# Set-up in two blocks with seven groups of gathers under the second, and one-hot rows by four scalar comparisons

### What is the reference?

```python
# layer 0, per edge (src, dst), heads H = 8 of O = 16
xl = (x @ W_l + b_l).reshape(-1, H, O)
xr = (x @ W_r + b_r).reshape(-1, H, O)
ee = (edge_attr @ W_e).reshape(-1, H, O)
m = leaky_relu(xl[src] + xr[dst] + ee, 0.2)
logits = einsum('eho,ho->eh', m, att)
exl = exp(logits - segment_max(logits, dst)[dst])
alpha = exl / (segment_sum(exl, dst)[dst] + 1e-16)
out = segment_sum(xl[src] * alpha[:, :, None], dst)
...
# layer 1, per edge
h = gelu(gelu(edge_scalar_attr @ W_mlp1 / sqrt(8)) @ W_mlp2 / sqrt(64))
w00, w01, w10, w11 = h @ Wp_00, h @ Wp_01, h @ Wp_10, h @ Wp_11
e0, e1 = feat0[src], feat1[src]
out0_a = w00 * e0 * ea0
out0_b = w11 * sum(e1 * ea1[:, None, :], -1) / sqrt(3)
out1_a = (w01 * e0)[:, :, None] * ea1[:, None, :]
out1_b = w10[:, :, None] * e1 * ea0[:, :, None]
n0, n1 = segment_sum(...out0..., dst), segment_sum(...out1..., dst)
```

### Which lines change?

The two projections are made one after the other, in two blocks. The first makes and stores `xl` alone. The second makes `xr` (its bias comes by a matmul with a row of ones), splits it out of PSUM, and prepares the small tables, while GpSimd gathers the rows of the first seven groups. The ring of gathered rows, its indices and their semaphores now belong to a `Ring` that lives through set-up and attention. Loads for later phases are waited for at the end of attention, the scaling of the convolution's weights moves to `update_nodes`, the accumulator is cleared in the set-up, and the set-up's semaphores are cleared later. In `convolution` the one-hot rows of a group come from four comparisons with a per-partition scalar, in place of one comparison of two broadcast tensors.

```diff
+EARLY = 7
+LATER = 11
+
+
+class Ring:
+
+
+    def __init__(self, nc, ctx, q):
+        self.q = q
+        self.idx = ctx.enter_context(nc.sbuf_tensor("ring_idx", [P, 2, B * TG], I32))
+        self.rows = ctx.enter_context(nc.sbuf_tensor("ring_rows", [P, SPAN, TG, D], F32))
+        self.idx_loaded = [ctx.enter_context(nc.semaphore(f"ring_idx_loaded{b}")) for b in range(2)]
+        self.gathered = [ctx.enter_context(nc.semaphore(f"ring_gathered{b}")) for b in range(SPAN)]
+        self.pool_turn = ctx.enter_context(nc.semaphore("ring_pool_turn"))
+        self.later_loaded = ctx.enter_context(nc.semaphore("ring_later_loaded"))
+
+    def load(self, eng, s, first, n):
+
+        eng.dma_start(self.idx[:, s.slot(2), 0:n * TG], self.q["src_tiles"][:, bass.ds(first.index(TG), n * TG)]).then_inc(self.idx_loaded[s.slot(2)], 16)
+
+    def gather(self, pool, k):
+
+        s, j, _ = place(k)
+        b = k.slot(SPAN)
+        if j == 0:
+            pool.wait_ge(self.idx_loaded[s.slot(2)], s.uses(2, 16))
+            pool.sem_inc(self.pool_turn, 1)
+        for t in range(TG):
+            pool.indirect_dma_start(self.rows[:, b, t, :], None, self.q["xl"][:, :],
+                                    bass.IndirectOffsetOnAxis(ap=self.idx[:, s.slot(2), j * TG + t:j * TG + t + 1], axis=0)
+                                    ).then_inc(self.gathered[b], 16)
+
+
...
+        with nc.Block() as block:
+            @block.sync
+            def _(sp):
+                sp.dma_start(sb["W_l"][:, :], q["L0_gnn_W_l"]).then_inc(weights_loaded, 16)
+                for c, loaded in enumerate(x_loaded):
+                    cols = slice(CHUNKS[c] * BN, CHUNKS[c + 1] * BN)
+                    sp.dma_start(sb["xT"][:, cols], q["xT"][:, cols]).then_inc(loaded, 16)
+                    if c == 0:
+                        sp.dma_start(sb["b_l"][:, :], in_each("L0_gnn_b_l")).then_inc(weights_loaded, 16)
+                for n in range(BATCHES):
+                    sp.wait_ge(rows_ready, n + 1)
+                    sp.dma_start(nodes("xl", n), rows[:, n % SLOTS, :, :]).then_inc(xl_stored[n % SLOTS], 16)
+                for b in range(SLOTS):
+                    sp.wait_ge(xl_stored[b], 16 * len(range(b, BATCHES, SLOTS)))
+
+            @block.tensor
+            def _(pe):
+                pe.wait_ge(weights_loaded, 32)
+                for n in range(BATCHES):
+                    if n in CHUNKS:
+                        pe.wait_ge(x_loaded[CHUNKS.index(n)], 16)
+                    at_least(pe, rows_ready, n - 7)
+                    for t in range(NB):
+                        last = nc.tensor.matmul(proj[:, n % 8, t * D:(t + 1) * D], sb["xT"][:, (n * NB + t) * P:(n * NB + t + 1) * P], sb["W_l"][:, :], start=True, stop=True)
+                    last.then_inc(xl_projected, 1)
+
+            @block.scalar
+            def _(act):
+                act.dma_start(lines[:, :], q["dst_lines"]).then_inc(lines_loaded, 16)
+                act.dma_start(group_base[:, :], q["group_base"]).then_inc(lines_loaded, 16)
+                ring.load(act, Step(0), Step(0), SIZES[0])
+                ring.load(act, Step(1), Step(SIZES[0]), SIZES[1])
+                for to, of in consts:
+                    act.dma_start(to, of).then_inc(consts_loaded, 16)
+
+            @block.gpsimd
+            def _(pool):
...
+            @block.vector
+            def _(dve):
+                dve.memset(last_limit[:, :], -BIG).then_inc(limits_ready, 1)
+                dve.memset(same[:, :, :], 0.0)
+                dve.memset(sb["minus_half"][:, :], -0.5)
+                dve.memset(sb["one"][:, :], 1.0)
+                dve.memset(ones_row[:, :], 1.0)
+                dve.memset(acc[:, :, :, :], 0.0)
+                dve.wait_ge(masks, 7)
+                dve.tensor_copy(sb["iota"][:, :], iota_i[:, :])
+                dve.tensor_copy(sb["row"][:, :], p_i[:, :])
+                dve.wait_ge(lines_loaded, 32)
+                dve.tensor_tensor(rel_lines[:, 0, :, :], ends, bc(group_base[:, :], 2, P), ALU.subtract).then_inc(rel_ready, 1)
+                dve.wait_ge(weights_loaded, 32)
+                for n in range(BATCHES):
+                    dve.wait_ge(xl_projected, n + 1)
+                    at_least(dve, xl_stored[n % SLOTS], n // SLOTS * 16)
+                    nc.vector.tensor_tensor(rows[:, n % SLOTS, :, :], proj[:, n % 8, :].rearrange("p (t f) -> p t f", f=D), bc(sb["b_l"][:, :], 1, NB), ALU.add).then_inc(rows_ready, 1)
+                dve.tensor_tensor(limit_sb[:, :], lines[:, 1:], lines[:, 0:TL * P], ALU.is_equal).then_inc(chain, 1)
+                dve.wait_ge(chain, 1)
+                dve.tensor_scalar(limit_sb[:, :], limit_sb[:, :], 2 * BIG, -BIG, ALU.mult, ALU.add).then_inc(limits_ready, 1)
+
+        with nc.Block() as block:
+            @block.sync
+            def _(sp):
+                for nth, table in enumerate(("rel_group", "rel_tile")):
+                    sp.wait_ge(rel_ready, nth + 1)
+                    sp.dma_start(q[table].rearrange("(p t e) -> p t e", p=LINES, e=P), rel_lines[:, nth, :, :]).then_inc(rel_stored, 16)
+                sp.wait_ge(limits_ready, 2)
+                sp.dma_start(q["limit"][0:E_PAD].rearrange("(p n) -> p n", p=LINES), limit_sb[:, :]).then_inc(limits_stored, 16)
+                sp.dma_start(q["limit"][E_PAD:E_PAD + 1].rearrange("(a n) -> a n", a=1), last_limit[:, :]).then_inc(limits_stored, 16)
+                for n in range(BATCHES):
+                    sp.wait_ge(parts_ready, n + 1)
+                    sp.dma_start(nodes("xr_parts", n), parts[:, n % SLOTS, :, :, :].rearrange("p t c f -> p t (c f)")).then_inc(parts_stored[n % SLOTS], 16)
+                for to, of in later:
+                    sp.dma_start(to, of).then_inc(ring.later_loaded, 16)
+                for b in range(SLOTS):
+                    sp.wait_ge(parts_stored[b], 16 * len(range(b, BATCHES, SLOTS)))
+                sp.wait_ge(limits_stored, 32)
+                sp.wait_ge(rel_stored, 32)
+
+            @block.gpsimd
+            def _(pool):
+                for k in range(EARLY):
+                    ring.gather(pool, Step(k))
+
+            @block.tensor
+            def _(pe):
+                pe.wait_ge(consts_loaded, 16 * len(consts))
+                for n in range(BATCHES):
+                    at_least(pe, parts_ready, n - 7)
+                    nc.tensor.matmul(proj[:, n % 8, :], ones_row[:, :], b_r_row[:, :], start=True, stop=False)
+                    for t in range(NB):
+                        last = nc.tensor.matmul(proj[:, n % 8, t * D:(t + 1) * D], sb["xT"][:, (n * NB + t) * P:(n * NB + t + 1) * P], sb["W_r"][:, :], start=False, stop=t == NB - 1)
+                    last.then_inc(xr_projected, 1)
+
+            @block.scalar
+            def _(act):
+                for n in range(BATCHES + 1):
+                    if n < BATCHES:
+                        act.wait_ge(xr_projected, n + 1)
+                        at_least(act, parts_stored[n % SLOTS], n // SLOTS * 16)
+                        nc.scalar.activation(parts[:, n % SLOTS, :, 0, :], proj[:, n % 8, :].rearrange("p (t f) -> p t f", f=D), ACT.Copy).then_inc(high_ready, 1)
+                    if n:
+                        g = n - 1
+                        act.wait_ge(rest_ready, g + 1)
+                        nc.scalar.activation(parts[:, g % SLOTS, :, 1, :], proj[:, g % 8, :].rearrange("p (t f) -> p t f", f=D), ACT.Copy).then_inc(mid_ready, 1)
+
+            @block.vector
+            def _(dve):
+                dve.tensor_tensor(rel_lines[:, 1, :, :], ends, ends[:, :, 0:1].broadcast_to([LINES, TL, P]), ALU.subtract).then_inc(rel_ready, 1)
+                for n in range(BATCHES + 1):
+                    if n < BATCHES:
+                        here = proj[:, n % 8, :].rearrange("p (t f) -> p t f", f=D)
+                        dve.wait_ge(high_ready, n + 1)
+                        nc.vector.tensor_tensor(here, here, parts[:, n % SLOTS, :, 0, :], ALU.subtract).then_inc(rest_ready, 1)
+                    if n:
+                        g = n - 1
+                        here = proj[:, g % 8, :].rearrange("p (t f) -> p t f", f=D)
+                        dve.wait_ge(mid_ready, g + 1)
+                        nc.vector.tensor_tensor(parts[:, g % SLOTS, :, 2, :], here, parts[:, g % SLOTS, :, 1, :], ALU.subtract).then_inc(parts_ready, 1)
+
+                dve.wait_ge(consts_loaded, 16 * len(consts))
+                group_first = base_all[0:H, :].rearrange("p (g t) -> p g t", t=TG)[:, :, 0]
+                group_last = last_all[:, :].rearrange("p (g t) -> p g t", t=TG)[:, :, TG - 1]
...
-                b = k.slot(NX)
-                s, j, _ = place(k)
-                if j == 0:
-                    pool.wait_ge(idx_loaded[s.slot(2)], s.uses(2, 16))
-                    pool.sem_inc(pool_turn, 1)
                 if not isinstance(k.i, int) or k.at >= NX:
                     pool.wait_ge(msg_ready, k.back(NX).uses())
```

(64 more changed lines are left out.)

150 lines of the change are left out of this document (60 added, 90 removed).

### Where does the old version spend its time?

The page is one execution under the profiler, slowest core; times in us unless marked ns, Lnnn a source line. Parts: engine busy times, 40 slices in busy tenths (PEclk is TensorE's granted clock), DMA queues, the critical chain, the costliest instruction groups (busy, mean ns, idle before and its releaser), DMA issues. The chain is left out here.

```text
span 5778.5 us, 82750 instructions
## 1 busy us (share of the span) xinstructions
PE 3837.4 (66%) x14828; PEld 2545.6 (44%) x14828; DVE 2996.8 (52%) x8179; ACT 1728.4 (30%) x5039; POOL 3434.3 (59%) x3353
## 2 busy tenths in 40 slices
PE   3566666666666666666675778677767767687777
PEld 2233333333343443344453456445544544454445
DVE  3233433444344433444586567466656655575666
ACT  1133333333333333333442222122222222222222
POOL 4455555555555555555355667677766766666763
PEclk6677788788887888888887888788778877887878
DMA  5333333343333333344312111111111111111111
GB/s 170 98 101 102 102 101 103 99 106 105 103 105 101 105 103 101 102 105 111 81 30 61 43 43 44 43 45 46 44 44 44 44 44 42 42 45 46 45 41 40
DMA packets 395171, 430.81 MB, mean 75 GB/s; under 512 B 194932, under 2 KB 286840, under 8 KB 394378
## 3 DMA queue, kind: packets, MB, share of 16 engines
q0 software_dynamic: 103168, 211.49, 14.5%
q1 hardware_dynamic: 291722, 216.82, 14.1%
HBM read 411.19 MB, written 16.78 MB: 74 GB/s over the span
## 5 line engine op out<-in xcount | busy, mean ns | idle before, releaser
L510 POOL DMA_INDIRECT attn_xl_rows<-xl,attn_idx x1612 | 1522.3, 944 | 1266.1 <-DVE attn_msg L703 729.5
L1073 POOL DMA_INDIRECT conv_rows<-feat,conv_idx x1612 | 1758.1, 1091 | 829.6 <-issue 517.8
L561 PE MATMUL attn_sums_ps<-attn_msg,attn_onehot 128*128 128x136 f32 x3224 | 580.3, 336 | 869.2 <-ACT attn_onehot L602 401.8
L1089 PE MATMUL conv_sums_ps<-conv_vals,conv_onehot 128*128 128x256 f32 x3224 | 917.1, 433 | 27.7 <-issue 22.3
L561 PEld LDWEIGHTS attn_sums_ps<-attn_msg,attn_onehot 128*128 128x128 f32 x3224 | 509.9, 234 | 911.8 <-DVE c_acc_attn L644 460.4
L1096 PE MATMUL conv_w_ps<-c_Wp,conv_hid 128*128 128x256 f32 x1612 | 499.7, 439 | 617.7 <-ACT conv_hid L1126 310.0
L1120 ACT ACTIVATE conv_scaled<-conv_w_ps,conv_edge 128x64 f32<-128x64 f32 x1612 | 373.9, 314 | 1611.0 <-remote 798.8
L709 DVE TENSOR_TENSOR attn_leaky<-attn_pre_ps,attn_fifth 128x512 f32<-128x512 f32 x403 | 277.1, 687 | 1010.3 <-ACT attn_fifth L595 505.9
L1089 PEld LDWEIGHTS conv_sums_ps<-conv_vals,conv_onehot 128*128 128x128 f32 x3224 | 650.8, 212 | 272.5 <-issue 151.9
L595 ACT ACTIVATE attn_fifth<-attn_pre_ps 128x512 f32<-128x512 f32 x403 | 238.3, 592 | 1704.7 <-remote 1146.5
L1096 PEld LDWEIGHTS conv_w_ps<-c_Wp,conv_hid 128*128 128x128 f32 x1612 | 343.8, 220 | 717.2 <-ACT conv_hid L1126 336.2
(11 more groups left out here) (164 smaller groups left out, 4539.9 us busy)
## 6 DMA issues: line engine op xcount, KB each, us to landing
c_xT<-in_attrT SPq DMA_DIRECT2D x403, 256.0 KB
attn_rel<-rel_group SPq DMA_DIRECT2D x403, 126.0 KB
attn_xl_rows<-xl,attn_idx POOLq DMA_INDIRECT x1612
conv_rows<-feat,conv_idx POOLq DMA_INDIRECT x1612
conv_radial<-in_radialT SPq DMA_DIRECT2D x806, 8.0 KB
attn_xr_win<-xr_parts SPq DMA_DIRECT2D x403, 31.5 KB
attn_limit<-limit SPq DMA_DIRECT2D x403, 16.0 KB
conv_idx<-in_src_tiles SPq DMA_DIRECT2D x403, 2.0 KB
```

The source lines that it names most:

```text
L510: pool.indirect_dma_start(xl_rows[:, b, t, :], None, q["xl"][:, :], bass.IndirectOffsetOnAxis(ap=idx[:, s.slot(2), j * TG + t:j * TG + t + ...
L561: last = nc.tensor.matmul(to, onehot[:, g.slot(2), t, :], msg[:, g.slot(2), t, :, :].rearrange("p h o -> p (h o)"), start=wins > 1 or t == ...
L1073: pool.indirect_dma_start(rows[:, k.slot(NX), t, :], None, q["feat"][:, :], bass.IndirectOffsetOnAxis(ap=idx[b][:, t:t + 1], axis=0)).then ...
L1089: last = nc.tensor.matmul(to, onehot[:, g.slot(2), t, :], vals[:, g.slot(2), t, :], start=wins > 1 or t == 0, stop=wins > 1 or t == TG - 1)
```

### What were the times without the change?

| | before |
|---|---|
| time, median of 3 runs | 5763.87 us (5728.69 to 5773.1) |
| the profiled execution, its own time | 5780.23 us |
| its span | 5778.5 us |
| PE busy | 3837.4 us (66%) |
| VectorE (DVE) busy | 2996.8 us (52%) |
| ScalarE (ACT) busy | 1728.4 us (30%) |
| GpSimd (POOL) busy | 3434.3 us (59%) |
| gathers of attention, L510 | 1612, 944 ns each |
| gathers of the convolution, L1073 | 1612, 1091 ns each |

### What did the forecast say?

The prediction took GpSimd's gathers to pace the second loop (2136 of 2400 us). It summed 5763.9 - 10 (comparisons) - 4 (set-up and start) to about 5750 us, 8 times in 10 between 5675 and 5800 us.

### Faster or slower?

Slower: a run takes 1.3% more time than it did.

The changed kernel took 5832.81 us (median of 10 runs, 5806.57 to 5861.25); the kernel before took 5762.51 us beside it (5722.12 to 5773.1). The ratio is 1.0133, 95% interval 1.0102 to 1.0164: slower by 1.3%, about 70 us.

A forecast was written before the change was run, and what follows sets the result against it.

The forecast's parts named there:

- The step that failed first: Second loop's one-hot step: four comparisons at 0.56 us against about 0.61 us for one; at most 20 us gained, 10 counted.
- the prediction's own rule: Second loop: GpSimd goes free sooner by the comparisons' time difference, about 0.05 us, in each of 403 groups: at most 20 us.
- The link from VectorE to GpSimd: Second loop: a gather beside VectorE's products is held until the one-hot comparison ends (4520.94 against 4520.92); about 232 us delay.
- the 35 us of gathers: Set-up: seven groups of gathers, 35 us of GpSimd, move under it; few of these reach the end.
- -4 us in all: Set-up and start of attention together: between +5 and -15 us, taken as -4 us.
- the term of 0 to 15 us: Set-up: it ends 0 to 15 us later, from an added block boundary and parts made after the gathered table.
- The way to the other side: Start 15 us later, three more VectorE instructions per group (120 us, half reaching the end): about 5840 us; slower by over 1%: 0.13.

### Why was the prediction wrong?

The prediction was 5750 us, between 5675 and 5800 us, and no change within 1% was held likeliest. The kernel took 5832.81 us against 5762.51 us, 1.3% longer.

**The main cause** is the four scalar comparisons of the second loop: the kernel before with this edit alone took 5815.51 us against 5764.3 us (ratio 1.0106, interval 1.0063 to 1.015). With the set-up in two blocks alone the kernel took 5769.65 us against 5764.3 us (1.0004, interval 0.9963 to 1.0045). The comparisons take more of VectorE's time, 0.78 us from their start to the next operation, where the one comparison took 0.60 us, and this time is enough for the loss: the one comparison stretched to 170 columns, with the same 0.78 us and no instruction more, took as much longer (1.0102 and, repeated, 1.012). That all of the loss comes by the time isn't shown: four comparisons of half the width, at 3.84 us a group of VectorE, cost 0.6%, while one over 149 columns, at 3.88 us, cost nothing.

**The step that failed first is a term of the sum that was mis-sized.** The prediction put the four at 4 x 0.14 = 0.56 us, from two scalar operations of the set-up on about one tile, against 0.61 us for the one comparison, and so took 10 us off. They took 0.78 us against 0.60, and the term was +51 us. The two operations of the set-up multiply by a constant of the instruction; the new comparisons read their scalar from SBUF for each partition. No run changes this alone, so that it makes the difference is not shown. They start 0.196 us apart. At half the width they were 0.163 us apart, so about 0.13 us of each is fixed, and paying it four times costs more than the faster streaming saves. That streaming is about 0.5 ns a column (0.033 us for 64 columns), against about 1.04 ns in the one comparison (0.69 less 0.60 us for 84 more). The Trainium skill says in "VectorE: DVE Perf Modes", section "The TRN2 errata", that operations with an SBUF source are slowed by a fixed cost per instruction, not by a factor; the fixed 0.13 us of these two widths fits that.

By the prediction's own rule, the difference times 403 groups, 0.18 us would have come to 73 us. That is near the loss, but the rule doesn't hold: for 149 columns it gives 36 us, and they cost nothing.

**The link from VectorE to GpSimd was misread.** The prediction took the one-hot comparison for what held the gather, since both ended within 0.02 us of each other. That was a coincidence of length. All 104 gathers of over 1.9 us that started while VectorE ran its products (L1175 to L1180) in the kernel before ended 0.90 us after the next operation, L1182, began. So did all of them at 149 and 170 columns, and 146 of 170 with the four comparisons alone, most of the rest 0.2 us later. What a longer one-hot step changes is the step of the two engines. GpSimd's two gathers, one free and one held, last as long as VectorE's group (0.94 + 0.30 + 2.24 + 0.30 = 3.78 against 3.80 us; 0.94 + 0.30 + 2.42 + 0.30 = 3.96 against 3.98 us). So where VectorE doesn't pause, the gathers can keep its time, two to a group, while each group of edges needs four. In back-to-back groups two fell into one in 109 of 192 groups before, in 134 of 188 after and in 176 of 195 with 170 columns (three in most others). Four gathers took 7.26 us there after and 6.47 us before; over the 416 gathers counted there, an estimate of the loss is (7.26 - 6.47) / 4 x 416 = 82 us. It is rough: the same working gives 39 us for 149 columns, which cost nothing. The loop took 92 us longer by GpSimd's own account, though in this one trace only 37 us of it were gathers' own time and 55 us were waits; in the kernel with the four comparisons alone it was 78 us of gathers and 36 us less of waits.

**The cost isn't a straight line.** A comparison over 149 columns lengthened the group from 3.79 to 3.88 us and cost nothing (0.9997, interval 0.9964 to 1.003): the gathers took 41 us more and the waits ahead of them 30 us less. At 3.97 us the gathers took 110 us more and the waits only 24 us less, and the loss appears. TensorE's own group fits this: at full clock it takes 3.84 us, and not less in any trace once the loop has filled. VectorE's 3.79 us was just under it, 3.88 us is 0.04 us over it, and 3.97 us is 0.13 us over it. So a longer comparison first fills VectorE's slack and then makes VectorE the slower engine, which stops pausing; no run changed TensorE's group to test this. The wider spacing alone is no more than an estimated 145 x 0.14 = 20 us of the 51 us that the four comparisons cost by themselves (145 groups of that trace were 3.98 us apart); that the rest comes by the gathers is argued, not shown. With a shorter comparison the waits grow faster than the gathers shrink: 107 columns cost 0.6% and 86 columns 1.1%. Of the five widths none was faster than the kernel before. Most of GpSimd's waits lie where TensorE's granted clock is low (281 of 340 us of gaps over 0.5 us before, 443 of 539 us with 86 columns). In the kernel SyncE loads the indices of a group only after it has waited for TensorE's first layer of five groups earlier, so a slow TensorE holds the indices up. Why these waits grow when VectorE's group is short stays open; no run here changed the loads of the indices. The clock isn't the cause of the loss of the four comparisons alone (mean granted clock 0.800, as before); in the changed kernel it was 0.796 and may have its part. Nor is a share of a few tenths of a per cent for the number of instructions excluded: three added small ones moved the comparison over 86 columns from 1.0113 to 1.0134, within the intervals.

**The set-up: the sum held, its parts didn't.** The prediction gave 0 to 15 us for a later end of the set-up, and expected few of the 35 us of gathers to reach the end, -4 us in all. The gathers did start 38 us earlier (44.8 against 82.7 us). But attention's first group came 32 us later (125.1 against 92.7 us), so the term of 0 to 15 us was too small. The second block's projection kept PE busy almost without a pause until 102 us, at a granted clock of 0.50, 26.9 us of it with matmuls for the bias, and the tables took VectorE until 115 us. By the 31st group both had gone: 321.1 us against 325.7 us, and 326.9 us in the run with the set-up alone. That few of the 35 us reach the end was right. In attention as a whole GpSimd waited 730 us for VectorE to be done with gathered rows (L703 on the page of the kernel before), so rows gathered earlier weren't what was missing. How the later start was made up so soon is not shown.

**The way to the other side** in the prediction, 5840 us, came near in number by luck, through another mechanism: a start later by 15 us, and three more instructions at 0.1 us of issue each. The run with more of VectorE's time and no more instructions shows that the number of instructions isn't needed for the loss.

### What carries over to other kernels?

Price a replacement by the same form of operand, not by the nearest name: a comparison with a scalar read from SBUF took 0.196 us where a multiplication by a constant took 0.14 us, and a split into four pays the fixed part four times. Before you lengthen an operation, look how much slack its engine has against the next slowest in the same stretch: here 3.79 against 3.84 us. Where GpSimd issues gathers beside VectorE, see whether the two have fallen into step, and vary the length of one operation by a few columns up and down before you credit a gain or a loss to it. A coincidence of two ends in one place of a timeline isn't a cause: look at the same pair at another length. And don't read a gain of 36 us from where a stage begins in one trace each, when seven kernels equal up to there reach the stage's last group between 2833 and 2888 us.

### What did the runs show of the hardware?

A gather's work on GpSimd takes 0.94 us. Started while VectorE runs a row of products with both inputs in SBUF, it can take 2.24 to 2.42 us, and then ends 0.90 us after the first operation behind that row begins, here one with an input from PSUM. It gets in there even when operations follow without a gap. Not every gather is held that long: of 436 that started in such a row in the kernel before, 285 ended there and the others earlier, most of them 0.90 us after one of the products began. A gather that started just after a one-hot comparison of two SBUF tensors ended 0.82 us after that comparison's end, which is 1.70 us after L1182 began at 128 columns and 1.88 us at 170; with the four scalar comparisons it ended 1.29 us after that operation began, 0.90 us after the second of the four began. So GpSimd does get in between short scalar comparisons. Only 12 and 18 gathers of the two traces with the four full comparisons started during them in back-to-back groups, so this gain was small.

The Trainium skill states in "SBUF — State Buffer", section "Who interferes with whom", that a VectorE instruction with two SBUF inputs contends with a GpSimd instruction that reads SBUF. In the section "Summary: rules for kernel authors" it adds that the second one to issue fully blocks until the first finishes. The gathers held by the one comparison (1.43 us instead of 0.94 us at 128 columns, 1.61 us at 170) agree with that; beside the row of products most were held through several instructions.

Two sizes were unexpected. A one-hot step 0.09 us longer than the kernel's own changed nothing (0.9997), and one 0.09 us shorter cost 0.6%. And the kernel before took 5764 us on one chip and 5854 us on another, which is more than the whole effect: only the ratios beside it can be compared.
